# Layer 3's mixer: rows turned straight after the layer norm, mean squares by a product with ones, norm factor applied behind the projections

## The chip, the cores and the metric

One Trainium2 chip, all 8 of its cores. Core c works on sequence c mod 4 of the batch, alone: there is no traffic between the cores. The time is device microseconds (us) of the slowest core, and the median of several executions is given. The engines of a core are named as in the profile: PE (TensorE, matrix products and transposes), DVE (VectorE), ACT (ScalarE), POOL (GpSimd) and SP (SyncE, here the issuer of DMAs).

## The reference, cut to what matters

Four layers, each with a mixer and a feed-forward half; each half is `x = x + gate * f(layernorm(x) * (1 + scale) + shift)`, where shift, scale and gate are vectors of 128 that belong to the layer. The change touches the mixer of layer 3 alone, from its layer norm to the start of its recurrence:

```python
h = _layernorm(x, axis=-1) * (1 + ca) + sa
x = x + ga * _L3_attn_ref(h, ...)

def _L3_attn_ref(x, w_in, b_in, A, Bm, Cm, Dv, w_out, b_out, g_norm):
    x_sub = x[:, ::2]
    x_sub = x_sub * rsqrt(mean(square(x_sub), axis=-1, keepdims=True) + EPS) * g_norm
    xz = einsum('bld,ed->ble', x_sub, w_in) + b_in
    x_proj, gate = split(xz, 2, axis=-1)
    c_sum = Cm.sum(axis=0)
    def step(h, xt):
        h = tanh(h * A + xt[:, :, None] * Bm)
        return h, h @ c_sum + Dv * xt
    h_last, ys = scan(step, h0, swapaxes(x_proj, 0, 1))
    out = swapaxes(ys, 0, 1) * silu(gate)
    out = einsum('bld,ed->ble', out, w_out) + b_out
    return repeat(out, 2, axis=1)
```

So of 512 tokens every second one (256) goes through a second norm (root mean square over the 128 channels, times a weight per channel), through two projections 128 to 128, and into 256 steps of a recurrence that can't be done in parallel.

## The kernel before

One core holds its 512 tokens as `X`, 128 partitions by 4 tiles of 128 channels (token on the partition), in f32. The eight halves of layers are eight blocks of code, one behind the other; all engines meet between two blocks. Within a block each engine has its own list of instructions, written out by hand, and waits for counters of the others; an engine does its list strictly in order. `drain` lets an engine wait for its own writes.

The head of layer 3's mixer, as written before the change:

- DVE takes the statistics of the layer norm (L204 to L210), ACT takes the square root (L218), DVE the reciprocal (L212). `dve_norm` then makes `h`: four instructions subtract the mean and multiply by the inverse deviation (L224), two multiply by the scale (L229), two add the shift (L232).
- Four DVE instructions square `h` and sum over the channels (L2273), one scales and adds EPS (L2276), ACT takes the root (L2248), DVE the reciprocal (L2280) and multiplies all of `h` by it into `xr` (L2282). Token is on the partition here, so the factor is one number for each partition and tile.
- PE turns `xr` (4 transposes into bank 6, L2233), so that the channel is on the partition. DVE reads every second column, multiplies by the weight `g_norm` (one number for each partition) and writes `xs`, 128 x 256 (L2287).
- PE makes two products of `xs` with the projection's halves into banks 0 and 1 (L2237). DVE adds a bias to the first: `x_in` (L2289). ACT puts the second through Silu with a bias: `gate` (L2250); its function table is loaded ahead of it.
- POOL multiplies `x_in` by `Bm` for four steps at a time into a ring of 64 steps (L2265). DVE and ACT then do the recurrence: for each step and each of two half chains a scan on DVE (L2304) and a Tanh on ACT (L2255); DVE also reads out the step before (L2295). Behind the loop come the product with the output weights (L2241) and the gated addition to `X`.
- On the side, unused for long: a product for `c_sum` (L2230) and its copy (L2284), and the filling of `decay` (L2277, L2278).

The helpers `pe_transpose_norm` and `dve_norm_alone` exist already: the blocks of four other halves use them, with `act_modulate_hT` (L290), which applies shift and scale as ACT copies the turned rows out of PSUM.

Of the kernel before, what the change touches and what calls it, by code (L numbers as in the profile page):

```python
# [8 lines left out]
ALU = mybir.AluOpType  # L9
ACT = mybir.ActivationFunctionType  # L10
# [3 lines left out]
P = 128  # L14
T = 512
NT = T // P
# [31 lines left out]
def bc(ap, shape):  # L48
    return ap.to_broadcast(shape)
# [171 lines left out]
def dve_norm(dve, nc, m, L):  # L221

    for j in range(NT):
        nc.vector.tensor_scalar(m.h[:, j, :], m.X[:, j, :], m.mean[:, j:j + 1], m.rstd[:, j:j + 1], ALU.subtract, ALU.mult)  # L224
    dve.drain()
    scale, shift = (mod_row(m, L.layer, 3 * L.half + k) for k in (1, 0))
    parts = (slice(0, NT // 2), slice(NT // 2, NT))
    for part in parts:
        nc.vector.tensor_tensor(m.h[:, part, :], m.h[:, part, :], scale[:, part, :], ALU.mult)  # L229
    dve.drain()  # L230
    for part in parts:
        nc.vector.tensor_tensor(m.h[:, part, :], m.h[:, part, :], shift[:, part, :], ALU.add).then_inc(L.h_ready, 1)  # L232
    dve.drain()
# [34 lines left out]
def pe_transpose_norm(pe, nc, m, L, bank, columns):  # L268

    for k in range(2):  # L270
        ins = nc.tensor.matmul(columns[:, k:k + 1], m.mod[:, L.layer, 3 * L.half + k, :], m.ident[:, 0:1], start=True, stop=True)
    ins.then_inc(L.columns_made, 1)
    for j in range(NT):
        pe.wait_ge(L.h_ready, j + 1)
        ins = nc.tensor.transpose(bank[:, j * P:(j + 1) * P], m.h[:, j, :], m.ident[:, :])
    ins.then_inc(L.hT_made, 1)
# [1907 lines left out]
def layer3_mixer(nc, m):  # L2184
# [8 lines left out]
    def col(name):  # L2193
        i = ROW_VECS + VECS.index('L3_attn_' + name)
        return cols[:, i:i + 1]

    with ExitStack() as ctx:
        def sb(name, shape, dt=F32):
            return ctx.enter_context(nc.sbuf_tensor("l3a_" + name, shape, dt))

        L = HalfLayer(nc, m, ctx, 3, 0)
        ms_ready, ms_root = L.counter("ms_ready"), L.counter("ms_root")
        xr_ready, xr_turned, xs_ready = L.counter("xr_ready"), L.counter("xr_turned"), L.counter("xs_ready")
        in_made, gate_ready, x_in_ready = L.counter("in_made"), L.counter("gate_ready"), L.counter("x_in_ready")
        c_sum_made, consts_ready = L.counter("c_sum_made"), L.counter("consts_ready")
        drive_ready = L.counter("drive_ready")
# [1 line left out]
        step_done = [L.counter(f"step_done{c}") for c in range(CHAINS)]  # L2208
        out_in_ready, out_made = L.counter("out_in_ready"), L.counter("out_made")
        xr = sb("xr", [P, NT, P])  # L2210
        ms = sb("ms", [P, NT])
        xs = sb("xs", [P, HALF])
        x_in, gate = sb("x_in", [P, HALF]), sb("gate", [P, HALF])
        c_sum, scrap = sb("c_sum", [P, S]), sb("scrap", [P, 2, S])

# [10 lines left out]
        with nc.Block() as block:  # L2226
            @block.tensor
            def _(pe):

                nc.tensor.matmul(bank[2][:, 0:S], m.ones[:, :], w['L3_Cm'][:, :], start=True, stop=True).then_inc(c_sum_made, 1)  # L2230
                pe.wait_ge(xr_ready, 1)
                for j in range(NT):
                    ins = nc.tensor.transpose(bank[6][:, j * P:(j + 1) * P], xr[:, j, :], m.ident[:, :])  # L2233
                ins.then_inc(xr_turned, 1)
                pe.wait_ge(xs_ready, 1)
                for k in range(2):
                    nc.tensor.matmul(bank[k][:, 0:HALF], m.wT[f'L3_in{k}'][:, :], xs[:, :], start=True, stop=True).then_inc(in_made, 1)  # L2237

                pe.wait_ge(out_in_ready, 1)
                for j in range(NT):  # L2240
                    ins = nc.tensor.matmul(bank[3][:, j * P:(j + 1) * P], xr[:, j, :], m.wT['L3_out'][:, :], start=True, stop=True)  # L2241
                ins.then_inc(out_made, 1)

            @block.scalar
            def _(act):
                act_statistics(act, nc, m, L)
                act.wait_ge(ms_ready, 1)
                nc.scalar.activation(ms[:, :], ms[:, :], ACT.Sqrt).then_inc(ms_root, 1)  # L2248
                act.wait_ge(in_made, 2)
                nc.scalar.activation(gate[:, :], bank[1][:, 0:HALF], ACT.Silu, bias=cols[:, ROW_BIN + 1:ROW_BIN + 2]).then_inc(gate_ready, 1)  # L2250

                for t in range(HALF):
                    for c, own in enumerate(chains):
                        act.wait_ge(pre_ready[c], t + 1)
                        nc.scalar.activation(ring[:, (t + 1) % RING, own, 0], pre[:, own, 1], ACT.Tanh).then_inc(step_done[c], 1)  # L2255

            @block.gpsimd
            def _(pool):
                nc.gpsimd.memset(ring[:, 0, :, 0], 0.0).then_inc(consts_ready, 1)
                pool.wait_ge(x_in_ready, 1)  # L2260
                for t in range(0, HALF, BATCH):
                    if t >= RING:

                        pool.wait_ge(pre_ready[CHAINS - 1], t - RING + BATCH)
                    nc.gpsimd.tensor_tensor(ring[:, t % RING:t % RING + BATCH, :, 1], bc(x_in[:, t:t + BATCH].unsqueeze(2), [P, BATCH, S]),  # L2265
                                            bc(w['L3_Bm'][:, :].unsqueeze(1), [P, BATCH, S]), ALU.mult).then_inc(drive_ready, 1)

            @block.vector
            def _(dve):
                dve_statistics(dve, nc, m, L)  # L2270
                dve_norm(dve, nc, m, L)
                for j in range(NT):
                    nc.vector.scalar_tensor_tensor(out=xr[:, j, :], in0=m.h[:, j, :], scalar=1.0, in1=m.h[:, j, :],  # L2273
                                                   op0=ALU.mult, op1=ALU.mult, accum_out=ms[:, j:j + 1])
                dve.drain()
                nc.vector.tensor_scalar(ms[:, :], ms[:, :], 1.0 / P, EPS, ALU.mult, ALU.add).then_inc(ms_ready, 1)  # L2276
                nc.vector.memset(decay[:, :, 0], 0.0)  # L2277
                nc.vector.tensor_copy(decay[:, :, 1], w['L3_A'][:, :])  # L2278
                dve.wait_ge(ms_root, 1)
                nc.vector.reciprocal(ms[:, :], ms[:, :])  # L2280
                dve.drain()
                nc.vector.tensor_tensor(xr[:, :, :], m.h[:, :, :], bc(ms[:, :].unsqueeze(2), [P, NT, P]), ALU.mult).then_inc(xr_ready, 1)  # L2282
                dve.wait_ge(c_sum_made, 1)
                nc.vector.tensor_copy(c_sum[:, :], bank[2][:, 0:S])  # L2284
                dve.wait_ge(xr_turned, 1)
                every_second = bank[6][:, :].rearrange("p (t two) -> p t two", two=2)[:, :, 0]
                nc.vector.tensor_scalar(xs[:, :], every_second, col('g_norm'), None, ALU.mult).then_inc(xs_ready, 1)  # L2287
                dve.wait_ge(in_made, 1)
                nc.vector.tensor_scalar(x_in[:, :], bank[0][:, 0:HALF], cols[:, ROW_BIN:ROW_BIN + 1], None, ALU.add).then_inc(x_in_ready, 1)  # L2289
                dve.drain()  # L2290
                dve.wait_ge(consts_ready, 1)

# [449 lines left out]
```

## Time and profile before

| | before |
|---|---|
| time, median of 3 executions | 932.27 us (931.34 to 933.11) |
| the profiled execution's own time | 935.7 us |
| span of its slowest core (core 6), from its first to its last instruction | 933.7 us |
| spans of all cores | 922.0 to 933.7 us |
| busy share of PE, DVE, ACT, POOL on core 6 | 61%, 71%, 45%, 31% |

The span is what the trace shows of one core; 2.0 us of the execution's time lie outside it. The shares are averages over eight blocks with different limits.

### The profile page before, as it was taken

The numbers are of one execution on the slowest core, as the hardware profiler recorded it, in microseconds if no ns is written. First come the engines' busy times: TensorE is split into PE (matmuls) and PEld (weight loads), VectorE is DVE, ScalarE is ACT, GpSimd is POOL, SyncE is SP. The second block draws the span as 40 slices with busy tenths as digits, with TensorE's granted clock in tenths as the row PEclk, the third lists the DMA queues.
The fourth block names the chain that finished last, engine by engine and source line by source line (L and its number), as shares of the span: only waits on it lengthen the run. The fifth ranks groups of instructions, "written<-read, shape, count | busy, mean of one in ns | idle before, by whom it ended". The sixth has DMA issues, their size and how long they took to land. (4 is left out here: it accounts for less than half of the span.)

```text
span 933.7 us, 10151 instructions; the slowest of 8 cores (922.0 to 933.7 us)
## 1 busy us (share of the span) xinstructions
PE 571.2 (61%) x2675; PEld 309.4 (33%) x2685; DVE 667.6 (71%) x1963; ACT 423.3 (45%) x1072; POOL 289.3 (31%) x290
## 2 busy tenths in 40 slices
PE   4699779759443859797979867688951000000475
PEld 2467553239311313232323324445630000000264
DVE  4721346363485999999998892686758999999555
ACT  3343247513234525454545532365635666666012
POOL 0000000011005989897986760200005222210100
PEclk9789959959665998999998998677865555555565
DMA  8600050000009987877795630000000000000100
GB/s 232 182 13 2 18 162 1 1 1 1 1 22 194 244 210 171 196 170 176 178 191 123 153 51 0 1 0 1 1 1 1 1 1 1 0 1 1 45 1 12
DMA packets 27361, 64.47 MB, mean 69 GB/s; under 512 B 3740, under 2 KB 6696, under 8 KB 27176
## 3 DMA queue, kind: packets, MB, share of 16 engines
q1 hardware_dynamic: 27304, 63.83, 28.5%
q8 instruction: 22, 0.36, 0.2%
q14 instruction: 35, 0.29, 0.1%
HBM read 62.64 MB, written 0.79 MB: 68 GB/s over the span
## 5 line engine op out<-in xcount | busy, mean ns | idle before, releaser
L1525 POOL TENSOR_TENSOR L_W<-l2a_in_row,l2a_uT 128x512 f32<-128x512 f32 x128 | 160.7, 1280 | 43.6 <-DMA l2a_in_row<-l2a_row_store 43.6
L1752 DVE TENSOR_TENSOR_SCAN L_W<-psum,L_W 128x1024 f32<-128x1024 f32 (+1 forms) x82 | 147.1, 1813 | 15.2 <-ACT psum L1472 11.2
L1375 PE MATMUL psum<-l2a_products,ident 128*128 128x512 f32 x256 | 129.1, 629 | 2.7 <-POOL l2a_products L1537 2.3
L2255 ACT ACTIVATE l3a_ring<-l3a_pre 128x32 f32<-128x32 f32 x512 | 106.0, 232 | 49.4 <-DVE l3a_pre L2304 49.1
L2304 DVE TENSOR_TENSOR_SCAN l3a_pre<-psum,l3a_ring 128x64 f32<-128x64 f32 x512 | 121.2, 278 | 5.0 <-POOL l3a_ring L2265 0.8
L1472 ACT ACTIVATE psum<-l2a_deltaT,side_by_side 128x511 f32<-128x511 f32 x128 | 83.8, 683 | 87.9 <-DVE L_W L1752 87.9
L2241 PE MATMUL psum<-turned,l3a_xr 128*128 128x128 f32 x8 | 2.1, 441 | 157.7 <-DVE l3a_xr L2316 157.7
L1537 POOL TENSOR_TENSOR l2a_products<-L_W,l2a_out_row 128x512 f32<-128x512 f32 x53 | 67.3, 1269 | 49.2 <-DVE L_W L1752 44.2
L2265 POOL TENSOR_TENSOR l3a_ring<-l3a_x_in,side_by_side 128x256 f32<-128x256 f32 x64 | 39.1, 622 | 89.8 <-DVE l3a_pre L2304 78.9
L1375 PEld LDWEIGHTS psum<-l2a_products,ident 128*128 128x128 f32 x256 | 49.6, 201 | 49.3 <-issue 43.7
L1495 ACT ACTIVATE l2a_exps<-psum 128x512 f32<-128x512 f32 x64 | 38.2, 597 | 42.8 <-PE psum L1339 33.6
L1045 POOL CAST l1b_ones<-ones 128x128 bf16<-128x128 f32 x1 | 0.3, 290 | 184.3 <-SPq L954 184.3
L2241 PEld LDWEIGHTS psum<-turned,l3a_xr 128*128 128x128 f32 x8 | 1.8, 327 | 158.4 <-DVE l3a_xr L2316 158.4
L2295 DVE SCALAR_TENSOR_TENSOR l3a_scrap<-l3a_ring,l3a_c_sum 128x64 f32<-128x64 f32 x256 | 51.7, 202 | 0.2 <-ACT l3a_ring L2255 0.2
L1763 DVE TENSOR_TENSOR l2a_products<-L_W,psum 128x512 f32<-128x512 f32 (+1 forms) x64 | 49.4, 772 | 2.6 <-PE psum L1304 1.0
L1704 DVE TENSOR_REDUCE l2a_top<-psum 128x1 f32<-128x512 f32 x64 | 43.1, 673 | 6.0 <-PE psum L1315 5.9
L1315 PE MATMUL psum<-l2a_k_turned,l2a_q_turned 72*128 72x512 bf16 x64 | 25.7, 402 | 27.8 <-DVE l2a_top L1704 26.7
L1304 PE MATMUL psum<-l2a_grouped,l2a_three_hot 96*128 96x512 bf16 x75 | 28.6, 405 | 22.0 <-DVE l2a_products L1763 18.7
L668 DVE SCALAR_TENSOR_TENSOR l0b_y<-psum,l0b_gates,l0b_y 128x128 f32<-128x128 f32 x32 | 9.0, 345 | 44.2 <-PE psum L581 44.2
L837 ACT ACTIVATE l1a_weights<-psum 128x512 f32<-128x512 f32 x64 | 33.7, 601 | 9.1 <-PE psum L791 9.1
L619 ACT ACTIVATE l0b_hidden<-psum,cols 128x512 f32<-128x512 f32 x32 | 21.9, 687 | 30.2 <-PE psum L590 29.5
L218 ACT ACT_TABLE_LOAD x8 | 10.3, 1283 | 48.9 <-PEq L954 11.2
(556 smaller groups left out, 1197.5 us busy)
## 6 DMA issues: line engine op xcount, KB each, us to landing
l2a_in_row<-l2a_row_store SPq DMA_DIRECT2D x64, 512.0 KB, 4.7
l2a_out_row<-l2a_row_store SPq DMA_DIRECT2D x53, 256.0 KB, 4.7
side_by_side<-in_side_by_side_dram SPq DMA_DIRECT2D x1, 2321.0 KB
L_W<-in_L_ffn_W_dram SPq DMA_DIRECT2D x1, 2048.0 KB
L_W<-in_L_ffn_wi_dram SPq DMA_DIRECT2D x1, 2048.0 KB, 11.8
l0a_wmod<-in_L_wmod_dram SPq DMA_DIRECT2D x4, 384.0 KB, 8.2
l3b_mask<-_ffn_attention_mask_dram SPq DMA_DIRECT2D x1, 1024.0 KB, 6.6
turned<-in_turned_dram SPq DMA_DIRECT2D x1, 512.0 KB, 6.9
```

The costliest lines, as they stand in the source:

```text
L1375: ins = nc.tensor.matmul(total[:, :], m.ident[:, :], products[:, p % SUMMED, i, :], start=(p == 0 and i == 0), stop=(p == PAIRS - 1 and i ...
L1472: nc.scalar.activation(decay[:, i, 1:T], deltaT[:, 1:T], ACT.Exp, scale=w['L2_A'][:, n:n + 1]).then_inc(decay_ready, 1)
L1495: nc.scalar.activation(exps[:, u % SLOTS, :], shifted_bank[:, :], ACT.Exp, scale=float(HD ** -0.5))\
L1525: nc.gpsimd.tensor_tensor(inputs[:, n % INPUTS, :], in_row[:, p % LOADS_IN, n % 2, :], uT[:, :], ALU.mult)\
L1537: nc.gpsimd.tensor_tensor(products[:, p % SUMMED, 1, :], state[p % STATES][:, 1, :], out_row[:, k % ROWS_OUT, :], ALU.mult).then_inc(pool_ ...
L1704: nc.vector.reduce_max(top[:, j, h:h + 1], score_bank[:, :], axis=AX.X).then_inc(top_ready, 1)
L1752: nc.vector.tensor_tensor_scan(state[p % STATES][:, rows, :].rearrange(both), decay[:, rows, :].rearrange(both), inputs[:, at + rows.start ...
L1763: nc.vector.tensor_tensor(products[:, p % SUMMED, rows, :], state[p % STATES][:, rows, :], out_rows(p), ALU.mult).then_inc(read, 1)
L2255: nc.scalar.activation(ring[:, (t + 1) % RING, own, 0], pre[:, own, 1], ACT.Tanh).then_inc(step_done[c], 1)
L2265: nc.gpsimd.tensor_tensor(ring[:, t % RING:t % RING + BATCH, :, 1], bc(x_in[:, t:t + BATCH].unsqueeze(2), [P, BATCH, S]), bc(w['L3_Bm'][:, ...
L2295: nc.vector.scalar_tensor_tensor(out=scrap[:, t % 2, :], in0=ring[:, (t + 1) % RING, :, 0], scalar=1.0, in1=c_sum[:, :], op0=ALU.mult, op1 ...
L2304: nc.vector.tensor_tensor_scan(pre[:, own, :].rearrange(flat), decay[:, own, :].rearrange(flat), ring[:, t % RING, own, :].rearrange(flat) ...
```

## The change

`dve_norm` gives way to `dve_norm_alone`: DVE only subtracts the mean and multiplies by the inverse deviation, four instructions, each of which signals. `pe_transpose_norm` turns each tile as it comes (bank 6), and before that makes two columns in bank 7 from the layer's shift and scale (products of 128 x 1). ACT copies these two columns to SBUF once as they are (`shift_scale`) and once times `g_norm` (`weighted`). From the turned rows, every second column, ACT makes two things: `squares` = (row * scale + shift) squared, and `xs` = row * scale * g_norm + shift * g_norm. PE multiplies `squares` by a matrix of ones, which gives the sum over the channels on every partition; ACT takes the root of sum / 128 + EPS into `root`, 128 x 256. PE makes the two projections of the un-normed `xs` meanwhile. DVE takes the reciprocal of `root`, multiplies the first projection by it, adds the bias (`x_in`), and multiplies the second by it; ACT does Silu with the bias on that. EPS comes as a column `eps` that POOL sets at the start of the block. Everything from the first POOL instruction on ring steps is unchanged.

```diff
 PE
-                pe.wait_ge(xr_ready, 1)
-                for j in range(NT):
-                    ins = nc.tensor.transpose(bank[6][:, j * P:(j + 1) * P], xr[:, j, :], m.ident[:, :])
-                ins.then_inc(xr_turned, 1)
+                pe_transpose_norm(pe, nc, m, L, bank[6], bank[7])
+                pe.wait_ge(squares_ready, 1)
+                nc.tensor.matmul(bank[3][:, 0:HALF], m.ones[:, :], squares[:, :], start=True, stop=True).then_inc(squares_summed, 1)
                 pe.wait_ge(xs_ready, 1)
                 for k in range(2):
                     nc.tensor.matmul(bank[k][:, 0:HALF], m.wT[f'L3_in{k}'][:, :], xs[:, :], start=True, stop=True).then_inc(in_made, 1)
 ACT
                 act_statistics(act, nc, m, L)
-                act.wait_ge(ms_ready, 1)
-                nc.scalar.activation(ms[:, :], ms[:, :], ACT.Sqrt).then_inc(ms_root, 1)
-                act.wait_ge(in_made, 2)
-                nc.scalar.activation(gate[:, :], bank[1][:, 0:HALF], ACT.Silu, bias=cols[:, ROW_BIN + 1:ROW_BIN + 2]).then_inc(gate_ready, 1)
+                act.wait_ge(L.columns_made, 1)
+                nc.scalar.activation(m.shift_scale[:, :], bank[7][:, 0:2], ACT.Copy)
+                nc.scalar.activation(weighted[:, :], bank[7][:, 0:2], ACT.Copy, scale=col('g_norm'))
+                act.drain()
+                every_second = bank[6][:, :].rearrange("p (t two) -> p t two", two=2)[:, :, 0]
+                act.wait_ge(L.hT_made, 1)
+                nc.scalar.activation(squares[:, :], every_second, ACT.Square, scale=m.shift_scale[:, 1:2], bias=m.shift_scale[:, 0:1])\
+                    .then_inc(squares_ready, 1)
+                nc.scalar.activation(xs[:, :], every_second, ACT.Identity, scale=weighted[:, 1:2], bias=weighted[:, 0:1])\
+                    .then_inc(xs_ready, 1)
+                act.wait_ge(eps_set, 1)
+                act.wait_ge(squares_summed, 1)
+                nc.scalar.activation(root[:, :], bank[3][:, 0:HALF], ACT.Sqrt, scale=1.0 / P, bias=eps[:, 0:1]).then_inc(root_ready, 1)
+                act.wait_ge(gate_in_ready, 1)
+                nc.scalar.activation(gate[:, :], gate[:, :], ACT.Silu, bias=cols[:, ROW_BIN + 1:ROW_BIN + 2]).then_inc(gate_ready, 1)
 POOL
+                nc.gpsimd.memset(eps[:, :], EPS).then_inc(eps_set, 1)
 DVE
                 dve_statistics(dve, nc, m, L)
-                dve_norm(dve, nc, m, L)
-                for j in range(NT):
-                    nc.vector.scalar_tensor_tensor(out=xr[:, j, :], in0=m.h[:, j, :], scalar=1.0, in1=m.h[:, j, :],
-                                                   op0=ALU.mult, op1=ALU.mult, accum_out=ms[:, j:j + 1])
-                dve.drain()
-                nc.vector.tensor_scalar(ms[:, :], ms[:, :], 1.0 / P, EPS, ALU.mult, ALU.add).then_inc(ms_ready, 1)
+                dve_norm_alone(dve, nc, m, L)
                 nc.vector.memset(decay[:, :, 0], 0.0)
                 nc.vector.tensor_copy(decay[:, :, 1], w['L3_A'][:, :])
-                dve.wait_ge(ms_root, 1)
-                nc.vector.reciprocal(ms[:, :], ms[:, :])
-                dve.drain()
-                nc.vector.tensor_tensor(xr[:, :, :], m.h[:, :, :], bc(ms[:, :].unsqueeze(2), [P, NT, P]), ALU.mult).then_inc(xr_ready, 1)
                 dve.wait_ge(c_sum_made, 1)
                 nc.vector.tensor_copy(c_sum[:, :], bank[2][:, 0:S])
-                dve.wait_ge(xr_turned, 1)
-                every_second = bank[6][:, :].rearrange("p (t two) -> p t two", two=2)[:, :, 0]
-                nc.vector.tensor_scalar(xs[:, :], every_second, col('g_norm'), None, ALU.mult).then_inc(xs_ready, 1)
+                dve.wait_ge(root_ready, 1)
+                nc.vector.reciprocal(root[:, :], root[:, :])
+                dve.drain()
                 dve.wait_ge(in_made, 1)
-                nc.vector.tensor_scalar(x_in[:, :], bank[0][:, 0:HALF], cols[:, ROW_BIN:ROW_BIN + 1], None, ALU.add).then_inc(x_in_ready, 1)
+                nc.vector.tensor_tensor(x_in[:, :], bank[0][:, 0:HALF], root[:, :], ALU.mult)
+                dve.drain()
+                nc.vector.tensor_scalar(x_in[:, :], x_in[:, :], cols[:, ROW_BIN:ROW_BIN + 1], None, ALU.add).then_inc(x_in_ready, 1)
+                dve.wait_ge(in_made, 2)
+                nc.vector.tensor_tensor(gate[:, :], bank[1][:, 0:HALF], root[:, :], ALU.mult).then_inc(gate_in_ready, 1)
                 dve.drain()
                 dve.wait_ge(consts_ready, 1)
```

## Rows read from the trace of the kernel before

**Rows 1.** Spans and mean granted clock of three of the eight cores.

```profile
core 0: 923.6 us, clock 0.785
...
core 4: 922.0 us, clock 0.789
...
core 6: 933.7 us, clock 0.768
```

**Rows 2.** The loop's scans on cores 0, 4 and 6: ns min/median/max, first and last start.

```profile
L2304 DVE TENSOR_TENSOR_SCAN l3a_pre<-psum,l3a_ring x512: 257/284/292, 698.8 to 853.8; 128x64 f32<-128x64 f32 x171
...
L2304 DVE TENSOR_TENSOR_SCAN l3a_pre<-psum,l3a_ring x512: 259/286/292, 696.1 to 851.0; 128x64 f32<-128x64 f32 x171
...
L2304 DVE TENSOR_TENSOR_SCAN l3a_pre<-psum,l3a_ring x512: 257/284/292, 708.1 to 863.1; 128x64 f32<-128x64 f32 x171
```

**Rows 3.** Order of time, core 6, block's head: start us, us, instruction, idle before.

```profile
698.04 0.20 ACT L218 ACTIVATE l3a_std<-rstd 128x4 f32<-128x4 f32 x1 [0.43 <-DVE rstd L210]
...
698.53 1.11 DVE L224 TENSOR_SCALAR h<-X,mean,rstd 128x128 f32<-128x128 f32 x4
699.72 0.76 DVE L229 TENSOR_TENSOR h<-h,mod 128x256 f32<-128x256 f32 x2
700.56 0.76 DVE L232 TENSOR_TENSOR h<-h,mod 128x256 f32<-128x256 f32 x2
...
702.85 1.28 ACT L2250 ACT_TABLE_LOAD   x1
...
703.87 1.12 PE L2233 MATMUL psum<-ident,l3a_xr 128*128 128x128 f32 x4 [6.84 <-DVE l3a_xr L2282]
705.02 0.48 DVE L2287 TENSOR_SCALAR l3a_xs<-psum,cols 128x256 f32<-128x256 f32 x1 [1.07 <-PE psum L2233]
...
705.56 2.08 PE L2237 MATMUL psum<-l3a_xs,turned 128*128 128x256 f32 x4 [0.58 <-DVE l3a_xs L2287]
706.82 0.48 DVE L2289 TENSOR_SCALAR l3a_x_in<-psum,cols 128x256 f32<-128x256 f32 x1 [1.32 <-PE psum L2237]
707.39 1.77 POOL L2265 TENSOR_TENSOR l3a_ring<-l3a_x_in,side_by_side 128x256 f32<-128x256 f32 x3 [10.89 <-DVE l3a_x_in L2289]
707.67 0.47 ACT L2250 ACTIVATE l3a_gate<-psum,cols 128x256 f32<-128x256 f32 x1 [3.54 <-PE psum L2237]
708.11 1.06 DVE L2304 TENSOR_TENSOR_SCAN l3a_pre<-psum,l3a_ring 128x64 f32<-128x64 f32 x4 [0.81 <-POOL l3a_ring L2265]
708.44 0.41 ACT L2255 ACTIVATE l3a_ring<-l3a_pre 128x32 f32<-128x32 f32 x2 [0.29 <-DVE l3a_pre L2304]
```

**Rows 4.** Order of time, core 6, head of layer 2's second half.

```profile
590.04 0.20 ACT L218 ACTIVATE l2b_std<-rstd 128x4 f32<-128x4 f32 x1 [0.43 <-DVE rstd L210]
590.15 0.15 ACT L292 ACTIVATE shift_scale<-psum 128x2 f32<-128x2 f32 x1
...
590.53 1.11 DVE L239 TENSOR_SCALAR h<-X,mean,rstd 128x128 f32<-128x128 f32 x4
...
592.21 0.78 ACT L295 ACTIVATE hT<-psum,shift_scale 128x512 f32<-128x512 f32 x1 [1.91 <-PE psum L275]
```

**Rows 5.** Groups by line and shape, core 6: busy us, mean ns of one.

```profile
L619 ACT ACTIVATE l0b_hidden<-psum,cols 128x512 f32<-128x512 f32 x32 | 21.9, 687 | 30.2 <-PE psum L590 29.5
...
L440 ACT ACTIVATE mod<-psum 128x256 f32<-128x256 f32 x4 | 1.5, 383 | 8.9 <-DVE mod L463 8.9
...
L232 DVE TENSOR_TENSOR h<-h,mod 128x256 f32<-128x256 f32 x8 | 3.0, 422 | 0.3
...
L860 DVE RECIPROCAL l1a_inverse<-l1a_inverse 128x16 f32<-128x16 f32 x4 | 1.0, 253 | 0.3
...
L1613 DVE RECIPROCAL l2a_msq<-l2a_msq 128x80 f32<-128x80 f32 x1 | 0.7, 653 | 0.3 <-ACT l2a_msq L1442 0.3
...
L515 DVE TENSOR_SCALAR l0a_y<-l0a_w_sums,l0a_vac_sum 128x128 f32<-128x128 f32 x4 | 0.9, 282 | 0.1
```

**Rows 6.** Busy us of each engine in a stretch, granted clock behind them, core 6.

```profile
703.80:708.10 4.30, 3.19 (x8) 1.89 (x8) 1.11 (x4) 0.76 (x2) 0.71 (x2) 0.50 0.00 0
```

More of the change, by code:

```diff
@@ L2201, in layer3_mixer @@
         L = HalfLayer(nc, m, ctx, 3, 0)
-        ms_ready, ms_root = L.counter("ms_ready"), L.counter("ms_root")
-        xr_ready, xr_turned, xs_ready = L.counter("xr_ready"), L.counter("xr_turned"), L.counter("xs_ready")
+        eps_set, squares_ready, squares_summed = L.counter("eps_set"), L.counter("squares_ready"), L.counter("squares_summed")
+        root_ready, xs_ready, gate_in_ready = L.counter("root_ready"), L.counter("xs_ready"), L.counter("gate_in_ready")
         in_made, gate_ready, x_in_ready = L.counter("in_made"), L.counter("gate_ready"), L.counter("x_in_ready")
@@ L2210, in layer3_mixer @@
         xr = sb("xr", [P, NT, P])
-        ms = sb("ms", [P, NT])
-        xs = sb("xs", [P, HALF])
+        eps, weighted = sb("eps", [P, 1]), sb("weighted", [P, 2])
+        xs, squares, root = sb("xs", [P, HALF]), sb("squares", [P, HALF]), sb("root", [P, HALF])
         x_in, gate = sb("x_in", [P, HALF]), sb("gate", [P, HALF])
```

## The prediction

> **What bounds the kernel now.** I read the spans of the cores first, then the groups of instructions by line and shape, then the block's head in order of time, and last the same view of an earlier block that already works the new way. The page's chain that ended last is of little use: it follows the end back through layer 3's second half only. Core 6 sets the time [rows 1]. In the block that changes, no engine is the bound as a whole: its long part is the recurrence, where each scan waits for a Tanh and each Tanh for a scan, and the head is one chain through DVE, PE, DVE, PE, DVE, POOL. The reader is to see two things. First, the loop's length hardly depends on when it starts: on cores 0, 4 and 6, which begin it at 698.8, 696.1 and 708.1, it takes 155.0, 154.9 and 155.0 us from the first scan to the last [rows 2]. Every engine but PE is in the loop and PE has nothing to do in it, so whatever the head saves moves the end of the loop by as much. Second, the head from the first norm instruction (698.53) to the first scan (708.11) is 9.58 us with little overlap [rows 3]. That is all the change can touch.
>
> **What stays.** The statistics and the ACT root end the same way, so DVE begins the norm at 698.53 in both. Behind `x_in`, POOL starts its first ring batch 0.09 after the DVE instruction ends (706.82 + 0.48, then 707.39), and the first scan starts 0.72 after that [rows 3].
>
> **The old chain, removed.** Scale and shift, 699.72 to 701.32; squares, sum, root, reciprocal and the multiplication, 701.4 to 703.8; transposes and copy to `xs` until 705.50; first projection and bias until 707.30; POOL and scan to 708.11 [rows 3].
>
> **The new chain, step by step.** The times are where I expect each step on core 6.
>
> 1. Norm and transposes. In layer 2's second half the same helpers run: norm begins at 590.53, and ACT begins on the turned rows at 592.21, 1.68 later [rows 4]. So ACT begins `squares` at 698.53 + 1.68 = 700.21. PE's two column products stand ahead of the transposes, behind the product for `c_sum`; in the earlier block ACT copied those columns at 590.15, before the norm had begun [rows 4]. Here PE has one more product ahead, and the second copy (0.15 plus a factor by pointer, below) ends by about 698.7, 1.5 us before it is needed. Cost nothing; if that cover were gone, 0.2 to 0.3.
> 2. `squares`, 128 x 256 out of PSUM with a scale and a bias, both one number for each partition. The plain copy of that size takes 383 ns, with a pointer for bias 474 (0.47 in the gate row), and at 512 columns one pointer is 687 and two are 0.78 us: 0.09 for each pointer [rows 3 to 5]. So 474 + 91 = 0.565 us, to 700.78. The source is every second column. No ACT row reads PSUM so, but DVE's do: L2287 reads every second column, L2289 reads them closely packed, both in 0.48 [rows 3]. I take no surcharge; the upper bound is the 0.78 of all 512 columns, 0.21 more.
> 3. The product with ones. PE starts 0.06 after `xs` is written (705.50 to 705.56), and the first consumer starts 1.26 after that, for a product of just this shape [rows 3]. The granted clock there is 0.50, the 1.2 GHz level [rows 6], and I take the same: PE comes out of the same idle stretch. 700.78 + 0.05 + 1.26 = 702.09.
> 4. The root: 128 x 256 from PSUM with a bias pointer, 0.474, to 702.56. Its table is in place since the first root; the copies, Square and Identity between them are of the cheap kind that in layer 2's second half ran behind a root with no load between them (for Copy and Identity) [rows 4]. For Square no row shows it: with a load of 1.28 before it (hidden, ACT idles from 698.7) and one before the root, behind `xs` (701.25 + 1.28 = 702.53 instead of 702.09), the price is 0.44. I take nothing.
> 5. The reciprocal of 128 x 256 on DVE, the dearest new term. 16 columns take 253 ns, 80 take 653: 6.25 ns a column [rows 5]. 653 + 176 * 6.25 = 1753 ns. With 0.03 for the signal: 702.59 to 704.35. The upper bound is 80 columns' whole time scaled, 653 * 3.2 = 2.09, 0.34 more.
> 6. The two projections are behind the ones product on PE. `xs` is written at 700.78 - 0.09 + 0.565 = 701.25, before PE is free. The second consumer of the old pair starts 0.85 behind the first (706.82, 707.67) [rows 3], so they are there at 702.94 and 703.79, 1.4 and 0.6 before DVE wants them. Hidden behind root and reciprocal; a reciprocal in no time would uncover only 0.4.
> 7. Multiply and add. A tensor-tensor product of 128 x 256 takes 422 [rows 5]; after a drain DVE needs about 0.08 (699.64 to 699.72 [rows 3]). Then the bias: 128 x 128 with one pointer takes 282 from SBUF to SBUF [rows 5]; twice the columns out of PSUM take 484 [rows 3]. I take 0.35, nearer to the SBUF row, since `x_in` is in SBUF. 704.35 + 0.08 + 0.42 + 0.08 + 0.35 = 705.28. Upper bound 0.13 more.
> 8. POOL at 705.37, first scan at 706.09.
>
> The sum: 708.11 - 706.09 = 2.02 us less.
>
> Side paths. DVE's product for the gate runs from 705.28 to 705.70, while POOL makes the first batch (until about 706.05): hidden. ACT then does Silu, about 0.50, from 705.73 to 706.23; the first Tanh is due 0.33 behind the first scan (708.11, 708.44) [rows 3], at 706.42. Margin 0.2 us. This is the new wait to watch: before, Silu ended at 708.14 with 0.3 in hand. Its table load (1.28) lies between 702.56 and 703.84, under the reciprocal. POOL's setting of `eps` is at the block's start. No DMA moves. The loop and all behind it stay.
>
> By the Trainium skill (VectorE: DVE Perf Modes, on the fixed hardware budget in its walkthrough) a reciprocal is an iterative divide with a repeat count of 8. If that meant eight cycles of the page's 0.96 GHz for each column, 256 columns would take some 2.13 us (an estimate from the page), and the sum would be 1.65 instead of 2.02. The trace is against the full eight: 80 columns would alone need 667 ns, and the row has 653 with everything [rows 5]. So this is rival A's first part under another name: its bound from rows, 0.34, is nearly the 0.37 that the page's reading adds, and its chance is in A's.
>
> **From this to the time.** The profiled execution took 935.7 us, 2.0 more than core 6's span; the sum gives 933.7. The median of the runs is 932.27, 3.4 lower, and nothing in the head depends on which execution it is. So 932.27 - 2.0 = 930.25, 0.22% less. All cores have the same head, so the slowest one stays so.
>
> **The rivals.**
>
> A. Part of the gain is lost in the head: the reciprocal at its upper bound (0.34), ACT's strided read (0.21), the bias from the wider row (0.13), a table load for Square (0.44). Any two of them leave 1.2 to 1.7: 930.6 to 931.1. For it: none of these shapes is in the trace. Against: each price was taken from a row near by.
>
> B. The gain passes the loop and shrinks or grows behind it. From the last scan to the end cores 0, 4 and 6 need 69.8, 71.0 and 70.6 us for the same work [rows 1, 2]; the clock that PE is granted there isn't the same on all cores (means of 0.785, 0.789 and 0.768 over the whole span [rows 1]). A shift by 2 us redraws this for core 6: from 0.8 less to 0.4 more. That gives 929.4 to 930.7.
>
> C. Slower: the loop's step becomes longer, because POOL's batches or Silu now fall otherwise against DVE's and ACT's instructions. A step is 155.0 / 256 = 0.605 us. 8 ns more in each step eats the gain, 15 ns make it slower by 0.2% (934.2 us). Against it: by the code every POOL batch after the first 16 waits for a scan, so the pattern sets itself anew, and loops that start 12 us apart differ by 0.1 us in all.
>
> D. The norm's chain is shorter, but Silu comes late or the projections bind: the first Tanh waits. Margins are 0.2 and 0.6; even Silu at full length behind the first scan costs once, 0.3 us: 930.6.
>
> **How the numbers follow.** A measurement of this kernel tells about 0.2% (1.86 us) from no change, and the forecast of 2.02 lies just beyond that line. Forecast as it stands, 0.60: the clocks of B spread it over the line, so 0.42 of it count as faster and 0.18 as the same. A 0.16 and D 0.04: the same. B with a gain of over 2.3 us: 0.10, faster; with a loss of over 0.4: 0.06, the same. C 0.04, slower. Together faster 0.52, same 0.44, slower 0.04. The range: A's lower end with B's loss, 932.27 - 1.2 + 0.4 = 931.5, and some of the execution's own spread (931.34 to 933.11) make 931.9; the forecast with B's gain makes 929.4, with spread 929.0. The middle of it is the forecast's.
>
> **What would show each step.** ACT begins `squares` 1.68 us after the norm; `squares` is 0.56 long; the root starts 1.3 behind it; no table load but Silu's between the two roots and the first Tanh; the reciprocal 1.75 (this is the term that can most be off); the products for the projections done before the reciprocal ends; the first scan 7.6 us after the norm's first instruction instead of 9.6; the first Tanh released by the scan and not by Silu; 155 us from first to last scan. The prediction is wrong if the reciprocal is beyond 2.1 us, if a table load appears on ACT between `xs` and the root, or if the loop takes over 156 us.

## The result, and the profile after

The changed kernel takes 930.41 us against 932.52 us for the kernel before (medians of 22 executions each). In some executions of either kernel the cores of a die show a lower granted clock and the time is some per cent longer; the medians hold these executions, the ratios below leave them out. The ratio is 0.9973, with a 95% interval of 0.9961 to 0.9985, so 0.27% less. A second comparison on another occasion, told below, gave 0.9981 (0.9963 to 1.0). The forecast was 930.25 us and 0.22% less.

First the span of the slowest core, then for the same core the block's start and the loop's scans (ns min/median/max, first and last start), as in [rows 1, 2]:

```profile
core 4: 928.6 us, clock 0.782
...
L204 DVE BATCH_NORM_STATS2 l3a_stats<-X x4: 276/276/294, 693.0 to 693.6; 128x6 f32<-128x128 f32 x4
...
L2310 DVE TENSOR_TENSOR_SCAN l3a_pre<-psum,l3a_ring x512: 262/290/292, 702.8 to 857.7; 128x64 f32<-128x64 f32 x171
```

I call **head** the time from the first statistics instruction of the block to the first scan, **loop** that from the first to the last scan, **tail** that from the last scan to the end of the core's span. Read from rows like these on all eight cores (in tenths):

| profile | head | loop | tail | mean tail |
|---|---|---|---|---|
| before | 11.7 to 11.8 | 154.9 to 155.4 | 69.7 to 71.0 | 70.15 |
| changed | 9.8 on all | 154.8 to 155.7 | 70.2 to 71.0 | 70.80 |

The head is 1.95 us shorter on every core. The span of the slowest core fell by 5.1 us (933.7 to 928.6), but that isn't all the change's: its block began at 693.0, where that of core 6 before began at 696.4, and nothing ahead of the block was changed. Such differences stand within one profile too: before, core 6 began the block 9.3 us after core 0, and between 600 and 690 us its mean granted clock was 0.79 against 0.89. A span compared with one other span would have told more than twice the truth; the head repeats to 0.1 us on all cores.

The changed head in order of time on core 4 (start us, us, instruction, idle before), to be held beside [rows 3]:

```profile
694.79 0.15 ACT L2247 ACTIVATE shift_scale<-psum 128x2 f32<-128x2 f32 x1
694.84 0.25 ACT L2248 ACTIVATE l3a_weighted<-psum,cols 128x2 f32<-128x2 f32 x1
...
695.17 1.11 DVE L239 TENSOR_SCALAR h<-X,mean,rstd 128x128 f32<-128x128 f32 x4
...
695.57 1.24 PE L275 MATMUL psum<-ident,h 128*128 128x128 f32 x4 [1.15 <-DVE h L239]
...
696.85 0.56 ACT L2252 ACTIVATE l3a_squares<-psum,shift_scale 128x256 f32<-128x256 f32 x1 [1.76 <-PE psum L275]
697.32 0.56 ACT L2254 ACTIVATE l3a_xs<-psum,l3a_weighted 128x256 f32<-128x256 f32 x1
...
697.47 1.22 PE L2233 MATMUL psum<-l3a_squares,ones 128*128 128x256 f32 x2 [0.65 <-ACT l3a_squares L2252]
...
698.48 1.91 PE L2236 MATMUL psum<-l3a_xs,turned 128*128 128x256 f32 x4
698.79 0.47 ACT L2258 ACTIVATE l3a_root<-psum,l3a_eps 128x256 f32<-128x256 f32 x1 [0.92 <-PE psum L2233]
699.28 1.28 ACT L2260 ACT_TABLE_LOAD   x1
699.29 1.75 DVE L2288 RECIPROCAL l3a_root<-l3a_root 128x256 f32<-128x256 f32 x1 [2.54 <-ACT l3a_root L2258]
701.12 0.42 DVE L2291 TENSOR_TENSOR l3a_x_in<-psum,l3a_root 128x256 f32<-128x256 f32 x1
701.62 0.35 DVE L2293 TENSOR_SCALAR l3a_x_in<-l3a_x_in,cols 128x256 f32<-128x256 f32 x1
701.89 0.42 DVE L2295 TENSOR_TENSOR l3a_gate<-psum,l3a_root 128x256 f32<-128x256 f32 x1
702.06 3.56 POOL L2276 TENSOR_TENSOR l3a_ring<-l3a_x_in,side_by_side 128x256 f32<-128x256 f32 x6 [8.90 <-DVE l3a_x_in L2293]
702.34 0.51 ACT L2260 ACTIVATE l3a_gate<-l3a_gate,cols 128x256 f32<-128x256 f32 x1 [1.78 <-DVE l3a_gate L2295]
702.79 1.06 DVE L2310 TENSOR_TENSOR_SCAN l3a_pre<-psum,l3a_ring 128x64 f32<-128x64 f32 x4 [0.48 <-POOL l3a_ring L2276]
703.11 0.41 ACT L2265 ACTIVATE l3a_ring<-l3a_pre 128x32 f32<-128x32 f32 x2 [0.26 <-DVE l3a_pre L2310]
```

The reader is to see that the chain runs norm, transposes, squares, ones product, root, reciprocal, and that DVE does nothing for 2.54 us before the reciprocal and PE nothing after 700.4. What was expected to hide does hide: the projections (698.48 to 700.39) end under the reciprocal, whose row is by far the longest of the chain. DVE's first instruction for `x_in` shows no wait on PE.

### The profile page after: what moved, and what is told of

It is laid out like the page before. It is cut to its first block and busy times, and to the rows that moved or that the text cites. A ratio compares the mean times of both kernels' runs of the same rounds, so it can differ in the third digit from the quotient of the medians.

```text
span 928.6 us, 10155 instructions; the slowest of 8 cores (918.2 to 928.6 us)
## 1 busy us (share of the span) xinstructions
PE 565.5 (61%) x2681; PEld 305.0 (33%) x2691; DVE 664.7 (72%) x1950; ACT 424.0 (46%) x1076; POOL 289.2 (31%) x291
## 5 line engine op out<-in xcount | busy, mean ns | idle before, releaser
L1752 DVE TENSOR_TENSOR_SCAN L_W<-psum,L_W 128x1024 f32<-128x1024 f32 (+1 forms) x82 | 147.1, 1812 | 13.5 <-ACT psum L1472 12.3
L218 ACT ACT_TABLE_LOAD x8 | 10.3, 1283 | 49.5 <-PEq L954 11.2
```

The lines of the kernel that those rows point to most:

```text
L1752: nc.vector.tensor_tensor_scan(state[p % STATES][:, rows, :].rearrange(both), decay[:, rows, :].rearrange(both), inputs[:, at + rows.start ...
```

## The experiments

All kernels below were profiled, and all but one also timed beside the kernel before. Since the head's length repeats within 0.1 us on all cores, and the time of a kernel only within 0.1 to 0.3%, the head decides between theories and the time shows whether the head passes through.

**Undo the early turning.** Shift and scale go back to DVE, the rest stays:

```diff
-                pe_transpose_norm(pe, nc, m, L, bank[6], bank[7])
+                pe_transpose_h(pe, nc, m, L, bank[6])
...
-                dve_norm_alone(dve, nc, m, L)
+                dve_norm(dve, nc, m, L)
...
-                act.wait_ge(L.columns_made, 1)
-                nc.scalar.activation(m.shift_scale[:, :], bank[7][:, 0:2], ACT.Copy)
-                nc.scalar.activation(weighted[:, :], bank[7][:, 0:2], ACT.Copy, scale=col('g_norm'))
-                act.drain()
-                nc.scalar.activation(squares[:, :], every_second, ACT.Square, scale=m.shift_scale[:, 1:2], bias=m.shift_scale[:, 0:1])\
+                nc.scalar.activation(squares[:, :], every_second, ACT.Square)\
-                nc.scalar.activation(xs[:, :], every_second, ACT.Identity, scale=weighted[:, 1:2], bias=weighted[:, 0:1])\
+                nc.scalar.activation(xs[:, :], every_second, ACT.Copy, scale=col('g_norm'))\
```

> Shift and scale go back to DVE ahead of the transposes (its four tensor-tensor halves, 1.60 us in the profile of before); the copies out of PSUM lose their two pointers; all else as in the changed kernel. The head is measured from the first statistics instruction of the block to the first scan: 11.74 us before, 9.78 changed. Chain theory (the head's length passes 1:1 to the end): squares begin 1.7 to 2.3 us later and are 0.18 shorter, head 11.3 to 11.9 us, time 0.998 to 1.002 of before. Rival (moving the factor behind the projections is what gains): head under 10.8, time still 0.998 or less.

Measured: head 11.5 to 11.6 us, ratio 1.0007 (0.9981 to 1.0033). Its head in order of time, core 5:

```profile
698.33 1.11 DVE L224 TENSOR_SCALAR h<-X,mean,rstd 128x128 f32<-128x128 f32 x4
699.51 0.76 DVE L229 TENSOR_TENSOR h<-h,mod 128x256 f32<-128x256 f32 x2
700.35 0.76 DVE L232 TENSOR_TENSOR h<-h,mod 128x256 f32<-128x256 f32 x2
700.83 1.12 PE L264 MATMUL psum<-ident,h 128*128 128x128 f32 x4 [4.01 <-DVE h L232]
...
701.98 0.38 ACT L2248 ACTIVATE l3a_squares<-psum 128x256 f32<-128x256 f32 x1 [3.95 <-PE psum L264]
```

The squares start 3.65 us behind the norm's first instruction instead of 1.68, and take 0.38 instead of 0.56 without their pointers: 1.97 - 0.18 = 1.79, and 9.8 + 1.8 = 11.6. Product with ones and factor behind the projections, by themselves, shorten the head by 0.15 us against the kernel before.

**Undo the place of the factor.** The factor is multiplied into `xs`, and the projections wait for it:

```diff
-                pe.wait_ge(xs_ready, 1)
+                pe.wait_ge(gate_in_ready, 1)
...
-                act.wait_ge(gate_in_ready, 1)
-                nc.scalar.activation(gate[:, :], gate[:, :], ACT.Silu, bias=cols[:, ROW_BIN + 1:ROW_BIN + 2]).then_inc(gate_ready, 1)
+                act.wait_ge(in_made, 2)
+                nc.scalar.activation(gate[:, :], bank[1][:, 0:HALF], ACT.Silu, bias=cols[:, ROW_BIN + 1:ROW_BIN + 2]).then_inc(gate_ready, 1)
...
-                nc.vector.tensor_tensor(x_in[:, :], bank[0][:, 0:HALF], root[:, :], ALU.mult)
-                dve.drain()
-                nc.vector.tensor_scalar(x_in[:, :], x_in[:, :], cols[:, ROW_BIN:ROW_BIN + 1], None, ALU.add).then_inc(x_in_ready, 1)
-                dve.wait_ge(in_made, 2)
-                nc.vector.tensor_tensor(gate[:, :], bank[1][:, 0:HALF], root[:, :], ALU.mult).then_inc(gate_in_ready, 1)
+                dve.wait_ge(xs_ready, 1)
+                nc.vector.tensor_tensor(xs[:, :], xs[:, :], root[:, :], ALU.mult).then_inc(gate_in_ready, 1)
+                dve.wait_ge(in_made, 1)
+                nc.vector.tensor_scalar(x_in[:, :], bank[0][:, 0:HALF], cols[:, ROW_BIN:ROW_BIN + 1], None, ALU.add).then_inc(x_in_ready, 1)
```

> The rows are turned early and the squares summed by the product with ones as in the changed kernel, but the factor is multiplied into xs ahead of the projections, which therefore wait for the reciprocal. Chain theory: 0.05 + 1.26 + 0.48 (product, bias out of PSUM) take the place of 0.08 + 0.35, head 9.78 + 1.36 = 11.1 us, time 0.9993 of before. Rival (early turning alone gives the gain, the place of the factor is worth nothing): head 9.8, time 0.997 to 0.998.

Measured: head 11.1 to 11.2 us, ratio 1.0008 (0.9989 to 1.0026). The rows that answer, core 1:

```profile
701.62 0.43 DVE L2291 TENSOR_TENSOR l3a_xs<-l3a_xs,l3a_root 128x256 f32<-128x256 f32 x1
702.10 2.08 PE L2236 MATMUL psum<-l3a_xs,turned 128*128 128x256 f32 x4 [2.91 <-DVE l3a_xs L2291]
703.36 0.48 DVE L2293 TENSOR_SCALAR l3a_x_in<-psum,cols 128x256 f32<-128x256 f32 x1 [1.31 <-PE psum L2236]
```

DVE's 1.31 us of waiting for PE is back. So 1.37 of the 1.95 us hang on the place of the factor, and 1.79 on the early turning: together more than the whole. If the two simply add, a kernel with neither would have a head of 9.78 + 1.37 + 1.79 = 12.94 us, 1.2 more than before. That is what the third part of the change would cost by itself (squares through the ones product, with a wide root and a wide reciprocal in place of narrow ones); the next experiment puts 1.5 us on the reciprocal. No run has this third part alone, so the sum is an estimate. Neither rival (one part alone gives the whole gain) stands: alone they shorten the head by 0.15 and 0.6 us.

**Leave the reciprocal out.** The projections are then multiplied by the root itself, not by its inverse.

```diff
-                nc.vector.reciprocal(root[:, :], root[:, :])
-                dve.drain()
```

> The wide reciprocal is left out, so the projections are multiplied by the root instead of its inverse (other numbers, same instructions behind it). Chain theory: the root is there 1.83 us earlier, but then the first projection is the last to come; head shorter by 1.4, 8.4 us; time 0.9960 to 0.9966 of before. Rival (the projections bind by more than I worked out, the reciprocal is mostly hidden): head shorter by under 0.7 us.

Measured: head 8.3 us on all cores, ratio 0.9974 (0.9952 to 0.9996). Core 3:

```profile
697.68 0.47 ACT L2258 ACTIVATE l3a_root<-psum,l3a_eps 128x256 f32<-128x256 f32 x1 [0.92 <-PE psum L2233]
...
698.55 0.42 DVE L2289 TENSOR_TENSOR l3a_x_in<-psum,l3a_root 128x256 f32<-128x256 f32 x1 [2.90 <-PE psum L2236]
```

The root ends at 698.15, but DVE starts 0.40 later and the releaser is now PE's projection. So the projections hide only this much of the reciprocal, as was worked out: 1.83 us are taken out of the chain and the head is 1.5 shorter.

**Three reciprocals.** `for _ in range(3)` around the reciprocal and its drain.

> The wide reciprocal is done three times over (the value comes out as one inverse). Chain theory with 1:1 passing: head longer by 2 * (1.753 + 0.08) = 3.67, 13.4 us; the block's end and the kernel's end later by 3.7 than the changed kernel's, time 1.0018 of before. Rival (slack behind the head swallows part): loop's end later by less than 3 us relative to the block's start.

Measured: head 13.4 to 13.5 us, ratio 1.0019 (1.0000 to 1.0038). Core 3:

```profile
698.53 5.41 DVE L2289 RECIPROCAL l3a_root<-l3a_root 128x256 f32<-128x256 f32 x3 [2.54 <-ACT l3a_root L2258]
704.01 0.42 DVE L2292 TENSOR_TENSOR l3a_x_in<-psum,l3a_root 128x256 f32<-128x256 f32 x1
```

The head is 3.67 us longer than the changed kernel's. The loop is 0.4 shorter on average (154.6 against 155.0 us), so the end of the loop comes 3.25 us later, counted from the block's start: more than the rival's 3, less than the 3.67 of passing 1:1. The ratio moved from 0.9973 to 1.0019, which is 4.3 us, with intervals of more than 1 us on either side, too wide to see the 0.4.

**The inverse root on ACT.** One ACT instruction in place of root and reciprocal:

```diff
-                nc.scalar.activation(root[:, :], bank[3][:, 0:HALF], ACT.Sqrt, scale=1.0 / P, bias=eps[:, 0:1]).then_inc(root_ready, 1)
+                nc.scalar.activation(root[:, :], bank[3][:, 0:HALF], ACT.Abs_reciprocal_sqrt, scale=1.0 / P, bias=eps[:, 0:1]).then_inc(root_ready, 1)
-                nc.vector.reciprocal(root[:, :], root[:, :])
-                dve.drain()
```

> ACT makes the inverse root in one instruction (Abs_reciprocal_sqrt in place of Sqrt), DVE's wide reciprocal goes. Chain theory: ACT has to load another table between xs and this instruction, 1.28 us from 697.88 to 699.16 in the changed kernel's times, 0.37 beyond the moment at which the sum is there; inverse root until 699.63; the first projection is there by about 699.6; DVE begins x_in at 699.7 instead of 701.12: head 9.8 - 1.4 = 8.4 us, time 0.996 of before. Silu's table load then ends at 700.9 and Silu at 701.4, the first Tanh is due at 701.7: still no wait. Rival (the two table loads come onto the path, or Silu delays the first Tanh): head 9.0 or more, or the first Tanh later than 0.33 behind the first scan.

Measured: head 9.2 to 9.3 us, ratio 0.9975 (0.9961 to 0.9989). The expectation of 8.4 missed by 0.85, and the rival's line (9.0 or more) was passed: a table load lies on the path, though Silu is in time. ACT's rows on core 7, with the product they wait for:

```profile
695.72 0.56 ACT L2254 ACTIVATE l3a_xs<-psum,l3a_weighted 128x256 f32<-128x256 f32 x1
...
695.87 1.22 PE L2233 MATMUL psum<-l3a_squares,ones 128*128 128x256 f32 x2 [0.66 <-ACT l3a_squares L2252]
...
697.17 1.28 ACT L2258 ACT_TABLE_LOAD   x1 [0.90 <-PE psum L2233]
698.47 0.47 ACT L2258 ACTIVATE l3a_root<-psum,l3a_eps 128x256 f32<-128x256 f32 x1
```

The table load was expected at 696.28, when `xs` is done. It starts at 697.17, released by the ones product. The activation has two waits in front of it (for `eps` and for the sum). The Silu in the same list has a single wait, and its load starts at once (699.28 in the changed kernel), ahead of what Silu waits for. The rows fit a load that carries one of the two waits, the one for the sum. This is inferred: no run keeps this load in its place with a single wait.

**Logarithm and exponential on ACT**, for the price of a table load that lies bare (profiled, but not timed beside the kernel before):

```diff
+                nc.scalar.activation(root[:, :], bank[3][:, 0:HALF], ACT.Ln, scale=1.0 / P, bias=eps[:, 0:1])
+                act.drain()
+                nc.scalar.activation(root[:, :], root[:, :], ACT.Exp, scale=-0.5).then_inc(root_ready, 1)
-                nc.vector.reciprocal(root[:, :], root[:, :])
-                dve.drain()
```

> The inverse root as exp(-0.5 * ln(x)) on ACT, again with no reciprocal on DVE. If Ln and Exp each bring a table load, the second one lies bare between the sum and x_in: Ln 699.16 to 699.63, load until 700.9, Exp until 701.4; DVE begins x_in at 701.45 instead of 701.12, head 10.1 us. If one table serves both: head 8.8 us. Either way this prices a table load on this path, which the prediction put at 0.44 had Square needed one.

Measured: head 11.0 us on all cores, 0.9 beyond the upper case. Core 5:

```profile
698.99 1.28 ACT L2258 ACT_TABLE_LOAD   x1 [0.90 <-PE psum L2233]
700.28 0.47 ACT L2258 ACTIVATE l3a_root<-psum,l3a_eps 128x256 f32<-128x256 f32 x1
700.81 1.28 ACT L2260 ACT_TABLE_LOAD   x1
702.10 0.42 ACT L2260 ACTIVATE l3a_root<-l3a_root 128x256 f32<-128x256 f32 x1
```

Ln and Exp brought a load each. Both loads lie bare, the first again behind the sum. A load with nothing over it costs its 1.28 us here, 0.01 to 0.02 behind it, and 0.06 between the end of Ln (with a drain) and the second load.

**The changed kernel again**, beside the two above and beside before.

> The changed kernel itself, to compare with the kernel before and with the one above on the same chip. Chain theory: head 9.8 us on every core, loop 155, time 0.9979 of before (1.95 us), within the interval of this comparison. Rival (a further gain of 0.5 us sits somewhere else, as the first comparison's 0.9973 suggests): ratio 0.9973 or less again, and the stretch behind the loop no longer than before on most cores.

Measured: head 9.7 to 9.8 us, loop 154.9 to 155.1, tail 69.9 to 70.9 (mean 70.53), ratio 0.9981 (0.9963 to 1.0000). This agrees with the head's 1.95 us (0.9979). The tail isn't shorter than before's (mean 70.15), so the profiles show no further gain behind the loop, and the interval of the first comparison holds 0.9979 too. The two comparisons don't exclude a difference of a few tenths of a us from anywhere else.

**The table called for early.** As the inverse root above, with a one-column activation where ACT is idle:

```diff
                 nc.scalar.activation(weighted[:, :], bank[7][:, 0:2], ACT.Copy, scale=col('g_norm'))
+                act.wait_ge(eps_set, 1)
+                nc.scalar.activation(root[:, 0:1], eps[:, 0:1], ACT.Abs_reciprocal_sqrt)
                 act.drain()
...
-                act.wait_ge(eps_set, 1)
                 act.wait_ge(squares_summed, 1)
```

> As inverse_root_on_act, but the table of the inverse root is called for earlier, by a one-column activation behind the copy weighted, and the wait for eps stands there too; in inverse_root_on_act the table load carried one of two waits and started only when the sum was there (0.9 us lost bare). In the changed kernel's times ACT is idle from 695.09 to 696.85: load until 696.4, one column until 696.6, so squares are not held. Chain theory: the sum at 698.79, inverse root until 699.26, first projection by about 699.6, x_in from 699.6 instead of 701.12: head 9.8 - 1.5 = 8.3 us, the same as with the reciprocal left out; time 0.9964 of before. Rival (squares held by the load, or Silu late): head 8.6 or more.

Measured: head 8.3 to 8.4 us, ratio 0.9974 (0.9947 to 1.0002). Core 7:

```profile
695.08 1.28 ACT L2250 ACT_TABLE_LOAD   x1
696.38 0.20 ACT L2250 ACTIVATE l3a_root<-l3a_eps 128x1 f32<-128x1 f32 x1
696.84 0.57 ACT L2254 ACTIVATE l3a_squares<-psum,shift_scale 128x256 f32<-128x256 f32 x1 [0.26 <-PE psum L275]
...
697.46 1.22 PE L2233 MATMUL psum<-l3a_squares,ones 128*128 128x256 f32 x2 [0.66 <-ACT l3a_squares L2254]
...
698.71 0.47 ACT L2259 ACTIVATE l3a_root<-psum,l3a_eps 128x256 f32<-128x256 f32 x1 [0.85 <-PE psum L2233]
...
699.64 0.42 DVE L2290 TENSOR_TENSOR l3a_x_in<-psum,l3a_root 128x256 f32<-128x256 f32 x1 [2.90 <-PE psum L2236]
```

The load lies in ACT's idle time, the squares still wait 0.26 for PE, and the head is as short as without any reciprocal; PE's projection is the releaser now. That is 1.45 us less head than the changed kernel. The timing can't tell the two apart: its interval is wide and holds both 0.9979 and the 0.9963 that the head implies (11.75 - 8.33 = 3.42 us). By the head it beats both kernels; by the measured time that isn't shown.

## Why the prediction was right, point by point, and the term that was off

- **What bounds it, and that the head passes 1:1.** Held for this change: loops of 154.9 to 155.4 us before and 154.8 to 155.7 changed, and a mean of 155.0 in both. It isn't exact in general: with the head of 13.4 us the loop gave back 0.4. That all of it reaches the kernel's end is shown only within the noise of the time: 0.15, 0.57, 1.95, 2.5 and 3.45 us less and 1.7 more would give 0.9998, 0.9994, 0.9979, 0.9973, 0.9963 and 1.0018. Measured were 1.0007 (late turning), 1.0008 (factor in front), 0.9973 and 0.9981 (changed), 0.9975 (inverse root on ACT), 0.9974 (no reciprocal) and 1.0019 (three), each with the value worked out from its head inside its interval. The intervals reach 1 to 2.6 us to either side of a ratio, so this is a weak test, and two of the three kernels with short heads came out 1 us slower than their head says.
- **Step 1**, squares 1.68 us behind the norm: 695.17 to 696.85, exact. The copies end at 695.09, 1.76 ahead of need (1.5 were written).
- **Step 2**, 0.565: 0.564, with a stride of two and no surcharge.
- **Step 3**, 1.26 from the product's start to its consumer: 697.47 to 698.79, 1.32. This is the only term of the sum that was off, 0.06 too low. The price came from a row where DVE takes the product, and here ACT takes it, but the engine isn't the cause. Four transposes take 1.15 us from PE's start to DVE (703.87 to 705.02 [rows 3]) and 1.15 to ACT (late turning, 700.83 to 701.98). And in the last experiment, where the wait for `eps` stands earlier and the root has one wait in front of it instead of two, the same ones product takes 1.25 or 1.26 to ACT on all eight cores (697.46 to 698.71), against 1.31 to 1.33 on all cores of the six profiles that put the square root behind two waits. So the term that was left out is most likely the second wait, for `eps`, which the prediction put at nothing: the function of the instruction changed in the same run, so this isn't separated from it.
- **Step 4**, root 0.474 and no table load for Square: both so; the one ACT load between the roots and the first Tanh is Silu's. The price that was named for the other case (0.44) was too low: it let the load start as soon as `xs` is done, and two runs show that a load in that place starts behind the sum, which makes 1.28. Since no load was needed, this didn't touch the sum.
- **Step 5**, the reciprocal, 1753 ns by a straight line through 16 and 80 columns: measured 1753. On the estimate of eight cycles a column that could be read out of the Trainium skill (VectorE: DVE Perf Modes, the fixed hardware budget), 2.13 us, the trace now decides at full width: (1753 - 653) / 176 is 6.25 ns a column, which is six cycles of the 0.96 GHz that the same page gives, and not eight.
- **Step 6**, the projections hidden with 0.4 us left bare if the reciprocal cost nothing: 0.40 us, by the run without it. The margin of 0.6 for the second projection counted to the end of the reciprocal; DVE wants it only at 701.89, 1.5 us after its end (700.39).
- **Step 7**, 0.42 and 0.35: 0.42 and 0.35. **Step 8**: POOL 0.09 behind, the scan 0.73 behind POOL.
- **The sum.** 9.58 became 7.62 from the norm to the first scan: 1.96 against 2.02. The missing 0.06 is step 3's. So the head alone forecasts 0.21% less; that the first ratio says 0.27% and the second 0.19% is noise as far as the runs tell.
- **Silu.** It ended at 702.85, the first Tanh began at 703.11, 0.32 behind its scan, released by the scan. The margin was 0.26 (0.2 written). Rival D didn't come.
- **The slowest core.** It was expected to stay the same one, since all cores have the same head. It was core 6 before and core 4 after, by where their blocks began.
- **Rivals A and C** didn't come: no part was dearer by over 0.06, the loop is as long. (Rival C's 15 ns a step would make 934.1 and not 934.2 us.)
- **Rival B** came in part. The slowest core's tail went from 70.6 to 70.9 us, inside the 0.8 less to 0.4 more that was given. But the mean over the eight cores went from 70.15 to 70.80, and to 70.53 in the second profile: up to a third of the head's gain was given back behind the loop in these profiles. The ratios don't show such a loss, and one profile each can't settle it. The whole span's mean clock, which the rival quotes, doesn't tell the tail: before, core 4 has the highest mean (0.789) and the longest tail (71.0).
- **The chances.** The forecast lay 0.02% beyond the line of 0.2% and was given 0.52. The first ratio (0.27% less) lies on the faster side of that line and the second (0.19%) just short of it, and both intervals hold it. That the first came out beyond it owes something to luck. The range was said to have the forecast in its middle; the middle of 929.0 and 931.9 is 930.45.

## What to carry to other kernels

When a chain of small instructions before a long serial loop is rebuilt, price it as a chain from rows of the same shapes, count the waits that stand in front of each instruction (a second one went with 0.06 us here), and judge it by the head's length in the profile: here that repeats to 0.1 us, where the block's start alone differed by 12 us between the cores of one run (684.3 to 696.4), for reasons that lie in other blocks. A wide factor on a slow instruction (a reciprocal of 256 columns in place of one of 4) cost 1.5 us of this head, about what each of the two other parts saves, so each of them without the other gives little (0.15 and 0.6 us) and both together 1.95. And look where a function table is loaded: a load that sits behind the wait of the instruction that needs it lies bare (1.28 us). Called for in an idle stretch of ACT, the table cost nothing, and with the inverse root made there the head was another 1.45 us shorter.

## What the runs showed of the hardware that was not expected

**The tail has lengths of its own.** Over all profiles the same tail takes from 69.4 to 72.1 us, mostly near 69.5 or 70.9, and one profile can hold both. In the profile of the last experiment cores 0 and 2 have tails of 71.0 and 69.4, behind last scans at 846.6 and 847.9. The rows in which they part, core 0 and then core 2 (the last line of each is the stretch of L2432 and L2434, columns as in [rows 6]):

```profile
864.23 5.16 PE L282 MATMUL psum<-count_up,ones 128*128 128x512 f32 x10
...
873.66 1.97 PE L2432 MATMUL psum<-h,l3b_slots 128*63 128x128 f32 x8 [4.28 <-DVE l3b_slots L2568]
875.42 0.96 PE L2434 MATMUL psum<-l3b_pos_weight,l3b_slots 128*63 128x2 f32 x8
...
873.60:876.30 2.70, 2.64 (x16) 2.63 (x16) 0.01 (x1) 0.00 (x0) 0.00 (x0) 0.50 0.03 6
```

```profile
865.49 6.56 PE L282 MATMUL psum<-count_up,ones 128*128 128x512 f32 x10
...
874.92 1.09 PE L2432 MATMUL psum<-h,l3b_slots 128*63 128x128 f32 x8 [2.87 <-DVE l3b_slots L2568]
875.85 0.57 PE L2434 MATMUL psum<-l3b_pos_weight,l3b_slots 128*63 128x2 f32 x8
...
874.90:876.40 1.50, 1.48 (x17) 1.47 (x17) 0.00 (x0) 0.00 (x0) 0.00 (x0) 1.00 0.05 11
```

Core 0's PE is faster at L282, but nothing comes of it: both cores then wait for DVE, and both start L2432 about 27.0 us behind their last scan. From there to the end of L2434 core 0, at a granted clock of 0.50, takes 1.2 us longer than core 2, at 1.00. This is most of the 1.6 us between the two tails; the rest wasn't traced. So the same clock is worth 1.2 us in one stretch and nothing in another, and the change shifts when the tail begins. That it draws longer or shorter tails on purpose isn't shown.

**The clock rises when PE has nothing left to do.** In the changed kernel the granted clock of core 4 was at 0.50, the 1.2 GHz level, through transposes and products, rose as the last product ended (700.39), stood at 1.00 while PE ran nothing, and was back at 0.50 from 704 us on:

```profile
699.00:700.00 1.00, 1.00 (x4) 0.59 (x2) 0.71 (x1) 0.98 (x2) 0.00 (x0) 0.50 0.00 0
700.00:701.00 1.00, 0.40 (x1) 0.00 (x0) 1.00 (x1) 0.56 (x1) 0.00 (x0) 0.69 0.00 0
701.00:702.00 1.00, 0.00 (x0) 0.00 (x0) 0.85 (x4) 0.00 (x0) 0.00 (x0) 1.00 0.00 0
...
704.00:705.00 1.00, 0.00 (x0) 0.00 (x0) 1.00 (x7) 0.66 (x4) 1.00 (x3) 0.51 0.00 0
```

The same rise stands on six of the eight cores of this profile and on four of the second profile of the same kernel. On the other cores, and on all eight before the change, the clock stays at 0.50 in the 14 us from the block's start. Where it rose, it came too late for any product of the head.

**A shorter loop.** With three reciprocals most loops took 154.3 to 154.6 us and with the late turning 154.5 to 154.7, against 154.8 to 155.1 for most of the others: 0.4 us less, or 1.5 ns a step. A late start alone isn't the reason, as the loops of the kernel before start behind a head of 11.7 and take 155.0. What sets it wasn't tried.
